# Last self-attention rows normalised inside cross-attention, and the first group's keys read back in four pieces

### What is the reference?

```python
x = _layernorm(x + _L0_attn_ref(x, ...))            # x: (4, 256, 256), 32 heads of 64
x = _layernorm(x + _L0_xattn_ref(x, ctx_2048, ...)) # 16 heads of 16
x = _layernorm(x + _L0_ffn_ref(x, ...))             # 64 experts, top 8

def _layernorm(x, axis=-1, eps=1e-05):
    m = jnp.mean(x, axis=axis, keepdims=True)
    v = jnp.var(x, axis=axis, keepdims=True)
    return (x - m) / jnp.sqrt(v + eps)

# in cross-attention, for each of the 4 batches
q = rms_norm(x @ w_q.T + b_q, g_q)
k = rms_norm(ctx_txt @ w_k.T + b_k, g_k)          # and k_img, v_img from the first 257 rows
img_x = attention(q, k_img, v_img)
txt_x = attention(q, k, v, kv_mask)
out = (txt_x + img_x) @ w_o.T + b_o
```

### What was edited?

The last batch of self-attention writes its sum with the residual to `keep.z_last` (a part of `keep.hT`, which is not in use there) and leaves its statistics, root and normalisation out. They are done in cross-attention: the statistics on VectorE after the maxima of the first group, the root on GpSimd, the normalisation at step 7 of the first batch; what reads those rows (the fourth batch) waits for them. The first group's keys come back in four pieces in place of three: tiles 0-3, 4-7, 8-9, 10-12, where they were 0-5, 6-9, 10-12. The semaphores `lens_in` and `consts_in` are one.

```diff
             def add_residual(b):
                 dve.wait_ge(xb_ready, at(b, 1, 1))
+                rows = z if b + 1 < B else keep.z_last
                 for q in range(QT):
                     dve.wait_ge(out_done, at(b, QT, q + 1))
-                    nc.vector.tensor_tensor(z[:, q, :], out_sum[:, q, :], x_bias[:, q, :], ALU.add).then_inc(z_ready, 1)
+                    nc.vector.tensor_tensor(rows[:, q, :], out_sum[:, q, :], x_bias[:, q, :], ALU.add).then_inc(z_ready, 1)
+                if b + 1 == B:
+                    return
...
                 if joined:
                     job(b + 1, 5)
-                normalize_rows(b)
+                    normalize_rows(b)
...
-                root(b)
                 if joined:
+                    root(b)
                     rope_sines(b + 1, AHEAD - 1)
...
-    FIRST_COLS, SECOND_COLS = 2 * 3 * P, 2 * 5 * P
+    FIRST_COLS, SECOND_COLS, THIRD_COLS = 2 * 2 * P, 2 * 4 * P, 2 * 5 * P
...
-                wait_stored(b * N_F + 3)
+                wait_stored(b * N_F + 2)
                 load_mask(b, 0, k_first_in)
                 load_keys(b, 0, 0, FIRST_COLS, k_first_in)
+                wait_stored(b * N_F + 4)
+                load_keys(b, 0, FIRST_COLS, SECOND_COLS, k_second_in)
                 wait_stored(b * N_F + 5)
-                load_keys(b, 0, FIRST_COLS, SECOND_COLS, k_second_in)
+                load_keys(b, 0, SECOND_COLS, THIRD_COLS, k_third_in)
                 wait_stored((b + 1) * N_F)
-                load_keys(b, 0, SECOND_COLS, L_ALL, k_in[0])
+                load_keys(b, 0, THIRD_COLS, L_ALL, k_in[0])
...
             def turn_x1(b):
...
+                if b == B - 1:
+                    pe.wait_ge(keep.late_norm, 8)
...
                 if g == 0 and i == 0:
                     pe.wait_ge(k_first_in, 16 * 7 * (b + 1))
+                if g == 0 and i == UNITS:
+                    pe.wait_ge(k_second_in, 16 * 6 * (b + 1))
                 if g == 0 and i == 2 * UNITS:
-                    pe.wait_ge(k_second_in, 16 * 6 * (b + 1))
+                    pe.wait_ge(k_third_in, 16 * 6 * (b + 1))
...
+            def late_statistics():
+                for q in range(QT):
+                    nc.vector.bn_stats(stats[:, q, :], keep.z_last[:, q, :]).then_inc(keep.late_norm, 1)
+                dve.wait_ge(keep.late_norm, 2)
+                for q in range(QT):
+                    nc.vector.bn_aggr(mean_var[:, q, :], stats[:, q, :]).then_inc(keep.late_norm, 1)
+                dve.wait_ge(keep.late_norm, 4)
+                nc.vector.tensor_scalar(var_eps[:, :], mean_var[:, :, 1], LN_EPS, None, ALU.add).then_inc(keep.late_norm, 1)
+
+            def late_normalize():
+                dve.wait_ge(keep.late_norm, 6)
+                for q in range(QT):
+                    nc.vector.tensor_scalar(keep.x[:, (B - 1) * QT + q, :], keep.z_last[:, q, :], mean_var[:, q, 0:1],
+                                            rstd[:, q:q + 1], ALU.subtract, ALU.mult).then_inc(keep.late_norm, 1)
...
+                    if not b and step == WO_STEP:
+                        late_normalize()
...
             for i in range(LEAD):
                 maximum(0, 1, i)
+            late_statistics()
```

More of the change, by code:

```diff
@@ L464, in add_residual @@
                     dve.wait_ge(stats_ready, at(b, QT, q + 1))
-                    dve.sem_inc(keep.passed, 1)
                     nc.vector.bn_aggr(mean_var[:, q, :], stats[:, q, :]).then_inc(mv_ready, 1)
@@ L1351, in cross_attention_and_experts @@
         ctx_in, w_in = keep.ctx_in, keep.w_in
-        lens_in, k_second_in, mask_step, rows_out = [sem(n) for n in ("lens_in", "k_second_in", "mask_step", "rows_out")]
+        k_second_in, k_third_in, mask_step, rows_out = [sem(n) for n in ("k_second_in", "k_third_in", "mask_step", "rows_out")]
         rows_first_in, rows_in, mid_ready = [sem(n) for n in ("rows_first_in", "rows_in", "mid_ready")]
@@ L1466, in work_read @@
                 engine.wait_ge(z_ready, at(b - 2, QT, QT))
-        N_C = 9
+        N_C = 9 + 3
         block = ctx.enter_context(nc.Block())
@@ L1473, in _ @@
         def _(sp):
-            sp.dma_start(key_row[:, :], dram["key_row"][:, :].partition_broadcast(B)).then_inc(lens_in, 16)
-            sp.dma_start(len_col[:, :], dram["lens"].rearrange("a b -> b a")).then_inc(lens_in, 16)
-            sp.dma_start(len_i[:, :], dram["lens"].partition_broadcast(P)).then_inc(lens_in, 16)
+            sp.dma_start(key_row[:, :], dram["key_row"][:, :].partition_broadcast(B)).then_inc(consts_in, 16)
+            sp.dma_start(len_col[:, :], dram["lens"].rearrange("a b -> b a")).then_inc(consts_in, 16)
+            sp.dma_start(len_i[:, :], dram["lens"].partition_broadcast(P)).then_inc(consts_in, 16)
             sp.wait_ge(pool_set, 4)
@@ L1879, in _ @@
             dve.wait_ge(consts_in, 16 * N_C)
-            dve.wait_ge(lens_in, 48)
             nc.vector.tensor_scalar(len_f[:, :], len_i[:, :], 0.0, None, ALU.max).then_inc(mask_step, 1)
@@ L2184, in add_out_bias @@
                     pool.wait_ge(z_ready, at(b, QT, 0))
+                if b == B - 1:
+                    pool.wait_ge(keep.late_norm, 8)
                 nc.gpsimd.tensor_tensor(x_bias[:, :, :], keep.x[:, b * QT:(b + 1) * QT, :],
@@ L2230, in _ @@
             add_out_bias(0)
+            pool.wait_ge(keep.late_norm, 5)
+            nc.gpsimd.tensor_tensor(rstd[:, :], var_eps[:, :], half_power[:, 0:QT], ALU.pow).then_inc(keep.late_norm, 1)
             for b in range(B):
@@ L2489, in sb @@
             return ctx.enter_context(nc.sbuf_tensor(name, shape, F32))
-        self.passed = ctx.enter_context(nc.semaphore("passed"))
+        self.late_norm = ctx.enter_context(nc.semaphore("late_norm"))
         self.ident = sb("ident", [P, P])
         self.hT = sb("hT", [P, KT, N_TOK])
+        self.z_last = self.hT[:, 0, 0:QT * D].rearrange("p (q d) -> p q d", q=QT)
         self.shared = sb("shared", [P, KT * QKV])
```

### What did one profiled run look like?

One profiled execution on the slowest core, in us unless ns is written; L12 is line 12 of the kernel. 1 busy time (PEld: TensorE's weight loads), 2 busy tenths in 40 slices (PEclk: granted clock), 3 DMA queues, 4 the chain that ended last, 5 costly groups with the idle time before them and its releaser, 6 DMA issues.

```text
span 1214.5 us, 20658 instructions
## 1 busy us (share of the span) xinstructions
PE 1131.9 (93%) x7220; PEld 710.7 (59%) x7220; DVE 841.9 (69%) x1605; ACT 572.9 (47%) x1472; POOL 527.6 (43%) x709
## 2 busy tenths in 40 slices
PE   7999999999987689999999999999999999999996
PEld 3555555555555445555554555454446788888885
DVE  5866866866845577765777578756767766766766
ACT  2641731732732436566566556655765333333331
POOL 5664654654634707730665046610001343343342
PEclk9999999999998889999999999999999999999999
DMA  9000000000102691266023721262103433333311
GB/s 346 21 10 1 10 9 1 10 9 1 50 1 53 130 169 36 51 110 116 14 60 74 109 47 51 66 91 43 42 15 98 131 110 113 105 116 112 103 62 44
DMA packets 59699, 83.22 MB, mean 69 GB/s; under 512 B 9832, under 2 KB 36906, under 8 KB 59476
## 3 DMA queue, kind: packets, MB, share of 16 engines
q1 hardware_dynamic: 35844, 65.34, 23.9%
q10 hardware_dynamic: 23760, 16.65, 4.6%
HBM read 70.70 MB, written 11.27 MB: 67 GB/s over the span
## 4 chain that ended last, share of the span: by engine, by line
PE 55%; DVE 8%; issue 3%; ACT 3%; POOL 1%; ACTq 0%; POOLq 0%; DVEq 0%
PE outs L1706 8%; PE wide L849 8%; PE wide L1561 7%; PE xscore L1684 6%; PE wide L1650 6%; PE wide L875 4%; DVE mx_part L1950 4%; PE outs L849 4%; PE xturn L849 4%; PE xscore L875 3%; ACT probs L2317 2%; DVE k_rest L1923 1%; PE xturn L1668 1%; PE xturn L1723 1%; PE xscore L1561 1%
## 5 line engine op out<-in xcount | busy, mean ns | idle before, releaser
L2317 ACT ACTIVATE probs<-xscore 128x512 f32<-128x512 f32 (+1 forms) x416 | 225.2, 596 | 102.9 <-PE xscore L1684 96.5
L1950 DVE TENSOR_REDUCE mx_part<-wide 128x1 f32<-128x448 f32 x384 | 214.7, 617 | 50.7 <-PE wide L1650 50.4
L1116 POOL TENSOR_TENSOR act_w<-prod,mix_w 128x512 f32<-128x512 f32 x66 | 107.0, 1622 | 183.8 <-DVE prod L1020 183.8
L1684 PE MATMUL xscore<-qTx,kTx 128*128 128x256 bf16 (+1 forms) x832 | 133.3, 276 | 12.1 <-ACT probs L2317 9.0
L1706 PE MATMUL outs<-probs,v 128*32 128x256 f32 (+2 forms) x1792 | 142.8, 393 | 0.1
L599 ACT ACTIVATE probs<-score,negm 128x128 f32<-128x128 f32 (+1 forms) x256 | 104.0, 419 | 61.2 <-DVE negm L394 53.1
L1650 PE MATMUL wide<-kTx,qT 128*128 128x448 bf16 (+1 forms) x512 | 122.4, 338 | 10.7 <-issue 6.9
L545 POOL TENSOR_TENSOR probs<-probs,rden 128x256 f32<-128x256 f32 (+1 forms) x128 | 103.7, 840 | 59.6 <-DVE rden L410 59.6
L516 POOL TENSOR_TENSOR y_sin<-hT,sin 128x256 f32<-128x256 f32 x80 | 93.8, 1193 | 70.3 <-DVE hT L437 69.3
L1684 PEld LDWEIGHTS xscore<-qTx,kTx 128*128 128x128 bf16 (+1 forms) x832 | 71.7, 99 | 73.3 <-ACT probs L2317 48.6
L849 PE MATMUL wide<-h_parts,w_parts 128*128 128x512 f32 x420 | 103.6, 394 | 0.4 <-DVE gated L1012 0.4
(11 more groups left out here) (212 smaller groups left out, 2044.4 us busy)
## 6 DMA issues: line engine op xcount, KB each, us to landing
mix_w<-mix_rows SPq DMA_DIRECT2D x66, 256.0 KB, 3.4
kTx<-key_parts SPq DMA_DIRECT2D x72, 200.1 KB
weights<-in_pairs SPq DMA_DIRECT2D x33, 384.0 KB, 3.1
key_parts<-k_parts ACTq DMA_DIRECT2D x24, 384.0 KB, 4.3
ctxT<-in_ctxT SPq DMA_DIRECT2D x4, 896.0 KB, 8.3
ctxT<-in_ctxT SPq DMA_DIRECT2D x4, 705.0 KB, 14.7
kTx<-key_parts SPq DMA_DIRECT2D x24, 96.0 KB
shared<-in_qkv_wT ACTq DMA_DIRECT2D x2, 1024.0 KB, 11.2
```

What stands on the lines that cost most here:

```text
L1116: self.nc.gpsimd.tensor_tensor(self.act_w[:, par, :], self.prod[:, par, :], self.mix[c][:, slot, :], ALU.mult)\
L1684: mm = nc.tensor.matmul(score[pair][0:n, e * T:(e + 1) * T], kT[:, g * GH + j, t * P:t * P + n], qT[:, g % 2, j, :], start=True, stop=True)
L1950: nc.vector.tensor_reduce(mx_part[:, q, e, c - 1:c] if c else mx[:, q, e, 0:1], max_bank(b, g, i)[:, 0:cols], AX_X, ALU.max).then_inc(mx_r ...
L2317: nc.scalar.activation(probs[0:n, m % 6, :, :].rearrange("p e t -> p (e t)"), score[pair][0:n, :], ACT.Exp).then_inc(exp_done, 1)
```

### How fast was the old version?

| | before |
|---|---|
| median of 3 runs | 1214.93 us |
| the profiled execution | 1216.25 us, its span 1214.5 us |
| TensorE, VectorE, ScalarE, GpSimd busy | 93%, 69%, 47%, 43% |
| last matmul of self-attention ends, first of cross-attention starts | 370.23, 376.04 us |
| TensorE idle ahead of the first chunk of maxima | 6.93 us |
| granted TensorE clock, 376.0 to 409.6 us | 0.93 |
| granted TensorE clock, 409.6 to 416.5 us; 416.5 to 423.0 us | 0.86; 0.62 |
| share of the 16 DMA engines busy, 409.6 to 416.5 us | 1.07 |

### Did it help?

About level: a run takes 0.15% less time than it did.

| | before | after |
|---|---|---|
| median (20 runs of each) | 1214.81 us | 1212.67 us |
| lowest to highest | 1212.29 to 1215.97 | 1210.07 to 1215.37 |
| ratio, 95% interval | | 0.9985, 0.9979 to 0.9992 |
| profiled execution; its span | 1216.25; 1214.5 us | 1210.33; 1208.5 us |

The change saves 1.8 us by the ratio (1.0 to 2.6), a quarter of what was forecast. The two profiled executions lie 5.9 us apart because the one of before is slower than its median and the one of after faster: what a single pair of traces shows must not be read as the gain.

What follows compares the result with a forecast made beforehand. Two TensorE idle gaps between self-attention's end and cross-attention's first scores were taken as the bound, with one chain after them: 1214.93 - 2.7 (first gap) - 4.0 (second gap) = 1208.2 us, range 1206.0 to 1211.0.

Steps and rivals of the forecast that it cites:

- the block ends at the residual add, 2.7 us saved, the moved work costs 0: End of self-attention: block ends at 370.69 instead of 373.43, 2.7 us saved; about 2 us of moved VectorE work fits slack.
- the first maxima start 4.5 us earlier: Start of cross-attention: first keys need only the second store, load begins at 403.3, first maxima near 412, 4.5 us earlier.
- the second chunk would want its keys at 418; I take off 0.5 us, 4.0 us gained: First group's second keys: waiting for the fourth store and six more transfers costs 0.5 us, leaving 4.0 us gained.
- full queues, later pieces come no sooner: Rival in the early-second-piece experiment: gain spent ahead of third and last pieces, at most 1.5 us under the change; no chance given.
- everything after follows in one chain, so a start made earlier should reach the end nearly whole: After the two gaps: TensorE is busy over nine tenths, so the 2.7 and 4.0 us should reach the end nearly whole.
- some 8 us: Cross-attention key loads: six more transfers and another SyncE wait delay later pieces and next group's keys, 1217 us; slower: 0.02.

### Why was the prediction wrong?

The forecast was 1208.2 us (1206.0 to 1211.0), faster; measured were 1212.67 us against 1214.81 us before. The direction was right, the forecast gain of 6.7 us was over three times too large. The main cause of the measured outcome: the moved normalisation gives all of the gain, and reading the first group's keys in four pieces takes part of it back. With the normalisation moved and three pieces kept, the kernel saved 4.5 us in one comparison (1210.55 against 1215.03 us) and 3.7 us in another (1209.93 against 1213.66 us); with the four pieces alone it saved nothing (1215.73 against 1215.03 us); both together saved 1.4 us (1212.26 against 1213.66 us) on the chip where three pieces saved 3.7 us. The four pieces lose because TensorE then waits some 5 us for the second piece, right ahead of the long chunks that set the end of the stage.

- Step "the block ends at the residual add, 2.7 us saved, the moved work costs 0": right in its mechanism. From the add's end to the next block's first instruction 3.02 us became 0.29 us, 2.73 us less, and from the first group's outputs to the end all traces need 742.6 to 743.8 us, with or without the moved work. The medians give this part more, 3.7 and 4.5 us. The 1 to 1.8 us beyond 2.73 are not settled: the interval of one of the two comparisons reaches down to 2.7 us, that of the other only to 3.2. The two traces with this part alone reach the first outputs of cross-attention 4.4 and 4.5 us earlier than that of the kernel before, but that one is 1.4 us slower than its median. Its granted clock around the turning of the maxima (the matmuls that turn the finished maxima of a group) was lower, 0.66 from 435 to 450 us against 0.77 from 430 to 445 us in those two, which is one candidate, argued only.

- Step "the first maxima start 4.5 us earlier": right in its mechanism and somewhat undersized. Counted from the end of self-attention, TensorE's first chunk of scores moved from 45.8 us to 36.0 in one trace of the change and to 37.7 in the other, which is 7.1 and 5.4 us beyond the 2.73; with the four pieces alone it came 4.9 us earlier.

- Step "the second chunk would want its keys at 418; I take off 0.5 us, 4.0 us gained": this is the one that failed. The four pieces gained nothing where 4.0 us were forecast: alone they measured 0.7 us slower than before, which the noise doesn't tell from nothing, and beside the moved normalisation they cost 2.3 us (1212.26 against 1209.93 us). "Second chunk" meant the second range of keys, the chunks of 448 keys from the ninth on. They set the end of this stage, since 24 maxima of about 0.56 us each follow on VectorE nearly without a pause. Their first maximum came only 5.8 us (one trace) and 3.9 us (another) earlier than before, 2.73 us of it from the moved normalisation. TensorE waited 4.9 and 5.2 us for the second piece in front of them, where 0.5 us had been taken off. The piece needs the fourth store; in three pieces the same columns hung on the third, which is issued 4 to 5 us earlier. That is what splitting at tile 4 really did: keys 512 to 704, which the second range needs, went from the third store to the fourth. The step also read a wrong row: 422.58 us is the tenth chunk, the ninth ran at 421.5, so by its own working the keys were wanted at about 417.

- What the forecast left out: the wait was moved behind the short chunks, so the restart fell into the limiting stretch. From the first 448-key maximum to the turning, the two traces with three pieces and the moved normalisation take 14.7 and 15.1 us and the three with four pieces and a late second one 16.3 to 17.0 us, so 1.1 to 2.2 us more. Some 1.0 us of it is seen directly: VectorE idles 1.46 us ahead of its second long maximum with four pieces, and 0.46 us or nothing with three. The restarted TensorE ran at 1.2 GHz (four matmuls in 1.91 us, 1.03 us at 2.4 GHz), after some 5 us in which it had done nothing; with the wait filled by matmuls that nobody reads the clock stayed full and that pause was 0.43 us. The rest of the difference is open: with the second piece read early, and no wait ahead of the ninth chunk, the stretch still took 15.9 us. The Trainium skill's page "TensorE: Matmul & The Clock Gate", section "What's actually happening", describes the throttled clock as the default that activity lifts; the trace agrees, in that the matmuls behind the wait were the slow ones.

- That the late second piece costs the time, and not the number of transfers, was tested by reading that piece early from columns already stored, with as many transfers of the same size: 1209.83 us, 5.2 us under before, where the change was 2.1 us under it. The rival "full queues, later pieces come no sooner" is thereby ruled out as the main cause.

- Step "everything after follows in one chain, so a start made earlier should reach the end nearly whole": missed too. The kernel with the second piece read early is no better than three pieces with the normalisation moved, within the noise (0.9959 against 0.9965 and 0.9961 of before). Its turning came at 58.8 us after the end of self-attention, 3.6 and 4.4 us ahead of the two traces with three pieces, but the second group's keys landed only at 61.7 us, TensorE waited 1.9 us for them, and the first outputs came only 1.9 and 2.0 us ahead. So even with no late second piece the 4.0 us of the forecast would not have come through whole.

- The case forecast as slower, "some 8 us" of delay, would add up to 1216.2 us and not to 1217; nothing hangs on it, as no run showed such a delay.

- What stays open: in three of the five traces with four pieces the fourth store was issued 5.1 us after the third, in the others and in all with three pieces 3.8 to 4.1 us. In those three the last projection of keys ahead of it ran at half the clock from start to end (1.91 us); but so it did in the trace with the second piece read early, where the store came 4.1 us after the third. TensorE's program up to that point is the same with three and four pieces, and counted from the end of self-attention the fourth store varies as much between the two traces of three pieces with the moved normalisation (32.8 and 34.3 us) as between the two of the change (32.9 and 34.55 us). That speaks for chance, but isn't known. And the traces of the two kernels overlap at the first outputs (93.7 and 97.8 us with four pieces, 95.6 and 95.7 us with three): the 2.3 us between the kernels are shown by the medians, and how they arise is read from two traces of each.

### What carries over to other kernels?

A wait that is removed at the head of a pipeline is worth what the next piece of data lets through: before splitting a load, list for every piece which store it needs, who consumes it, and when, and price the consumer that sets the stage's end, here the long chunks and not the first. If a wait can't be removed, it was cheaper here in front of the short work than inside the stretch where another engine is already the limit. Work done in front of a barrier by one or two engines while all others are done is the safest to move: its 2.7 us came back in full here. And a change worth 2 us of 1200 can't be judged from one trace of each kernel.

### What did the runs show of the hardware?

The time of one kernel goes together with the granted clock of a short stretch; which of the two causes the other no run here shows. From 430 to 445 us the clock was 0.89 in one trace of the change and 0.77 in another:

```profile
430.00:445.00 15.00, 11.92 (x99) 5.56 (x100) 11.80 (x32) 6.51 (x12) 1.22 (x3) 0.89 1.05 199
```

```profile
430.00:445.00 15.00, 11.02 (x71) 4.36 (x68) 10.75 (x30) 5.38 (x10) 1.22 (x3) 0.77 1.04 167
```

The first is the faster execution (1210.33 us), the second the slower (1214.15 us), of the same program, and outside 370 to 450 us both run at the full clock nearly throughout (0.98 to 1.00). Among the 20 runs of the change, those with a mean clock of 0.994 took 1210.3 and 1210.5 us, those with 0.986 or 0.987 took 1214.6 to 1215.4 us; yet the fastest, 1210.07 us, had 0.991. The Trainium skill's page "TensorE: Matmul & The Clock Gate" says in its section "What's actually happening" that the number of cold matmuls differs between runs of one kernel; the two rows agree in kind.

Stores that ScalarE issues took longer once keys were being read in number. In the profiled execution of after, a store landed 4.0 to 4.4 us after its issue before any key was read, 4.2 to 4.7 us after it while the first piece was being read, and 5.8 to 6.3 us after it while the second and third were (DMA busy share about 1). These last stores also follow one another more closely (1.4 to 2.8 us apart, against 4 us), so which of the two slows them isn't shown. The Trainium skill's page "DMA: Bandwidth & Descriptors", section "Queues, rings and completion order", says that each of the 16 DMA engines takes turns between the queues that have work; no run here shows the turns themselves.
